# Two buffers for the scattered rows, and a semaphore in place of a drain

**Profile.** One profiled execution on the slowest core, in us unless ns is written; L12 is line 12 of the kernel. 1 busy time (PEld: TensorE's weight loads), 2 busy tenths in 40 slices (PEclk: granted clock), 3 DMA queues, 4 the chain that ended last, 5 costly groups with the idle time before them and its releaser, 6 DMA issues. The chain is left out here.

```text
span 1196.5 us, 27257 instructions
## 1 busy us (share of the span) xinstructions
PE 1012.5 (85%) x8478; PEld 820.8 (69%) x8479; DVE 677.9 (57%) x1802; ACT 537.3 (45%) x1056; POOL 250.1 (21%) x285
## 2 busy tenths in 40 slices
PE   3992799998999998999998318999999999999991
PEld 3881566766666666666665216888888888888881
DVE  3112467867787777787774233555545555555550
ACT  1221467756677776777774103332323323233230
POOL 0002000202222212221111410332322323223232
PEclk9996689979999999999997558999999999999996
DMA  3222011212222222222212241322323223233225
GB/s 39 61 60 74 18 45 54 75 46 72 74 79 79 71 78 74 73 73 73 69 60 61 65 139 37 56 50 41 54 37 54 50 41 54 37 53 54 36 37 155
DMA packets 85302, 73.48 MB, mean 61 GB/s; under 512 B 26780, under 2 KB 82902, under 8 KB 85078
## 3 DMA queue, kind: packets, MB, share of 16 engines
q1 hardware_dynamic: 56438, 52.91, 15.9%
q0 software_dynamic: 19424, 19.01, 9.3%
q10 hardware_dynamic: 9408, 1.15, 0.7%
HBM read 43.08 MB, written 33.98 MB: 64 GB/s over the span
## 5 line engine op out<-in xcount | busy, mean ns | idle before, releaser
L1422 ACT ACTIVATE hg<-ps,b1s 128x256 f32<-128x256 f32 x312 | 122.2, 474 | 297.4 <-PE ps L1563 297.4
L1563 PE MATMUL ps<-xs,ws 128*128 128x256 bf16 x1872 | 215.5, 276 | 21.3 <-issue 15.6
L1563 PEld LDWEIGHTS ps<-xs,ws 128*128 x1872 | 183.4, 99 | 50.3 <-issue 27.0
L1578 PE MATMUL ps<-ws,hs 128*128 x1872 | 210.6, 273 | 0.0
L1578 PEld LDWEIGHTS ps<-ws,hs 128*128 128x128 bf16 x1872 | 183.2, 98 | 20.7
L1524 POOL DMA_INDIRECT acc<-yt,target x78 | 126.2, 1617 | 48.6 <-issue 48.6
L779 POOL DMA_INDIRECT rows<-pay,slot x64 | 77.8, 1215 | 253.4 <-DVE slot L944 224.3
L1465 DVE CAST hs<-hg 128x1024 bf16<-128x1024 f32 x78 | 56.4, 723 | 110.7 <-ACT hg L1422 110.7
L625 ACT ACTIVATE p<-ps 125x752 f32<-125x752 f32 x128 | 101.8, 795 | 35.7 <-PE ps L1107 34.5
L641 ACT ACTIVATE qs<-ps 2x500 fp32r<-2x500 f32 x128 | 74.0, 578 | 51.8 <-PE ps L1139 44.9
L1467 DVE TENSOR_TENSOR hs<-hg,hs 128x1024 bf16<-128x1024 f32 x78 | 95.6, 1225 | 2.7
(11 more groups left out here) (200 smaller groups left out, 1602.9 us busy)
## 6 DMA issues: line engine op xcount, KB each, us to landing
wraw<-in_L_ffn_w SPq DMA_DIRECT2D x128, 128.0 KB
tile_in<-rows SPq DMA_DIRECT2D x39, 272.0 KB, 2.8
h_ln<-acc SPq DMA_DIRECT2D x17, 250.0 KB
acc<-hout SPq DMA_DIRECT2D x16, 250.0 KB
h_new<-acc SPq DMA_DIRECT2D x16, 250.0 KB
acc<-h_new SPq DMA_DIRECT2D x16, 250.0 KB
out<-acc SPq DMA_DIRECT2D x1, 4000.0 KB, 14.6
rows<-p SPq DMA_DIRECT2D x5, 272.0 KB
```

The lines of the kernel that those rows point to most:

```text
L1422: ins = act.activation(hg[u][:, j, :], hidden(j), ACT.Gelu, bias=b1s[:, bass.ds(e, 1), j])
L1563: mm = pe.matmul(hidden(j), w, xs[u][:, c, xp, :], start=n == 0, stop=n == 3 * DC - 1)
L1578: mm = pe.matmul(ps[:, BY + u, t * D:(t + 1) * D], hs[u][:, j, hp, t * 128:(t + 1) * 128], w, start=j == 0 and hp == 0 and wp == 0, stop=j ...
```

**Starting point.**

| what | value |
|---|---|
| median of 3 runs | 1196.72 us (1195.96 to 1198.17) |
| the profiled execution | 1198.32 us, span 1196.5 us |
| TensorE busy (PE) | 1012.5 us, 85% |
| VectorE busy (DVE) | 677.9 us, 57% |
| ScalarE busy (ACT) | 537.3 us, 45% |
| GpSimd busy (POOL) | 250.1 us, 21% |
| four-DMA scatter of `pay`, line 779 | x64, 1215 ns each |

**Reference program.**

```python
def reference(x, ...):
    h = _L0_tok_ref(x, ...)                        # patches of 16 samples -> [16, 250, 256]
    h = h + _L0_attn_ref(_layernorm(h), ...)       # 16 heads of 16, causal, low-rank Q and KV
    h = h + _L0_ffn_ref(_layernorm(h), ...)
    return h

def _L0_ffn_ref(x, router_w, router_b, w1, b1, w2, b2):
    logits = jnp.einsum('bsd,de->bse', x, router_w) + router_b
    probs = jax.nn.softmax(logits, axis=-1)
    topv, topi = jax.lax.top_k(probs, 2)
    gates = jnp.sum(jax.nn.one_hot(topi, 8) * topv[..., None], axis=-2)
    out = jnp.zeros_like(x)
    for e in range(8):
        h = jax.nn.gelu(jnp.einsum('bsd,df->bsf', x, w1[e]) + b1[e], approximate=False)
        y = jnp.einsum('bsf,fd->bsd', h, w2[e]) + b2[e]
        out = out + gates[..., e:e + 1] * y
    return out
```

**Change tried.** The buffer `pay` is split in two, used in turn by even and odd sequences, with a semaphore `slots_ready` for each. `ln2` waits for the scatter of the sequence before the last. The drain in `factors` gives way to a semaphore that the power instruction sets. `place` waits for the scatters before it overwrites the slots. So that the buffer's number is a constant, the loops hold two bodies, and five bodies stand ahead of them instead of three. To make room, small tiles are laid over others that are not in use at the time.

```diff
-        pay = sb("pay", [TT, 2, PW], F32)
+        pay = [sb(f"pay{u}", [TT, 2, PW], F32) for u in range(2)]
...
-                pool.memset(pay[:, :, :], 0.0)
+                for u in range(2):
+                    pool.memset(pay[u][:, :, :], 0.0)
...
-                def ln2(b, first=False):
+                def ln2(b, u, first=False):
                     act.wait_ge(ln2_ready, b + 1)
                     if not first:
 
-                        act.wait_ge(scattered, 64 * b)
-                    normalise(h_new, 1, pay, x2_ready)
+                        act.wait_ge(scattered, 64 * (b - 1))
+                    normalise(h_new, 1, pay[u], x2_ready)
...
-                for b in range(3):
-                    body(b, b, False)
-                with act.Fori(3, LAST) as b:
-                    body(b, 3, False)
-                body(LAST, 3, True)
+                for b in range(5):
+                    body(b, b % 2, b, False)
+                with act.Fori(0, (LAST - 5) // 2) as k:
+                    body(2 * k + 5, 1, 5, False)
+                    body(2 * k + 6, 0, 5, False)
+                body(LAST, LAST % 2, LAST, True)
...
                 def factors(b, k, var_ready, done):
 
                     pool.wait_ge(var_ready, b + 1)
-                    pool.tensor_tensor(rstd[:, k, :], var_e[:, k, :], minus_half[:, :], ALU.pow)
-                    pool.drain()
+                    pool.tensor_tensor(rstd[:, k, :], var_e[:, k, :], minus_half[:, :], ALU.pow
+                                       ).then_inc(rstd_made[k], 1)
+                    pool.wait_ge(rstd_made[k], b + 1)
                     pool.tensor_tensor(shift[:, k, :], less_mean[:, k, :], rstd[:, k, :], ALU.mult).then_inc(done, 1)
 
-                def scatter(placed):
+                def scatter(k, u):
                     pool.wait_ge(ln1_var, 1)
-                    pool.wait_ge(slots_ready, placed)
+                    pool.wait_ge(slots_ready[u], k)
...
-                with pool.Fori(1, LAST - 1) as placed:
-                    factors(placed + 3, 0, ln1_var, ln1_ready)
-                    scatter(placed)
-                    factors(placed, 1, ln2_var, ln2_ready)
+                with pool.Fori(1, (LAST - 1) // 2) as k:
+                    for u in range(2):
+                        factors(2 * k + 2 + u, 0, ln1_var, ln1_ready)
+                        scatter(k, u)
+                        factors(2 * k - 1 + u, 1, ln2_var, ln2_ready)
...
-                def place(b):
+                def place(b, u, first=False):
...
-                    dve.tensor_copy(slot[:, :, :], slotf[:, :, :]).then_inc(slots_ready, 1)
+                    if not first:
+
+                        dve.wait_ge(scattered, 64 * b)
+                    dve.tensor_copy(slot[:, :, :], slotf[:, :, :]).then_inc(slots_ready[u], 1)
```

More of the change, by code:

```diff
@@ L80, in build @@
         identb = sb("identb", [128, 128], BF16)
-        table = sb("table", [1, 2, NTAB], I32)
-        starts = sb("starts", [1, E], I32)
+        wd = sb("wd", [128, DC, 2, 2, LOW], F32)
+        wd_row = wd[0:1, :, :, :, :].rearrange("p c k r l -> p (c k r l)").bitcast(I32)
+        table = wd_row[:, 0:2 * NTAB].rearrange("p (k n) -> p k n", k=2)
+        starts = wd_row[:, 2 * NTAB:2 * NTAB + E]
         count = sb("count", [128, E], F32)
@@ L327, in sb @@
             return own.enter_context(nc.sbuf_tensor(name, shape, dt))
-        wd = sb("wd", [128, DC, 2, 2, LOW], F32)
+        wd = env["wd"]
         wuh = [sb(f"wuh{k}", [128, H // 2, 2, 4, DK], F32R) for k in range(2)]
@@ L343, in attention @@
         ones = sb("ones", [TT, 128], BF16)
-        iota_i = sb("iota_i", [TT, E], I32)
         iota_e = sb("iota_e", [TT, 1, E], F32)
-        tok_i = sb("tok_i", [TT, 2], I32)
         token = sb("token", [TT, 2], F32)
-        reg_i = sb("reg_i", [128, E], I32)
         minus_half = sb("minus_half", [TT, 2], F32)
@@ L367, in attention @@
         mx = sb("mx", [TT, 2, 4], F32)
-        mxt = sb("mxt", [TT, 2, 2, 2, LOW], F32)
+        mxt = sb("mxt", [TT, 2 * LOW + 8], F32)
+        max_cells = mxt[:, 0:2 * LOW].rearrange("p (a c) -> p a c", a=2)[:, :, MAXROW:MAXROW + 8].rearrange(
+            "p a (t r w) -> p t r a w", t=2, r=2)
         p_all = sb("p", [128, 2, 4, BS], F32)
@@ L374, in attention @@
         crow = setup_part[0:1, 3 * D:3 * D + 512].rearrange("p (k n) -> p k n", n=128)
+        free = 3 * D + 512
+        iota_i = setup_part[0:TT, free:free + E].bitcast(I32)
+        reg_i = setup_part[:, free + E:free + 2 * E].bitcast(I32)
+        tok_i = setup_part[0:TT, free + 2 * E:free + 2 * E + 2].bitcast(I32)
         taken = [0]
@@ L401, in attention @@
         x2t = xnt
-        pay = sb("pay", [TT, 2, PW], F32)
+        pay = [sb(f"pay{u}", [TT, 2, PW], F32) for u in range(2)]
         lg = sb("lg", [TT, 2, E], F32)
-        lgx = sb("lgx", [TT, 2, E], F32)
         ex = sb("ex", [TT, 2, E], F32)
@@ L411, in attention @@
         hotb = sb("hotb", [TT, 2, E], BF16)
-        rank = sb("rank", [TT, 2, E], F32)
+        rank = topi[:, :, :].bitcast(F32)
         slotf = sb("slotf", [TT, 2, 2], F32)
@@ L477, in _ @@
                 pool.memset(below[:, :], 1.0)
-                pool.memset(mxt[:, :, :, :, :], 0.0)
+                pool.memset(mxt[:, :], 0.0)
                 pool.memset(v[:, :, :, :], 0.0)
                 pool.memset(minus_half[:, :], -0.5)
-                pool.memset(pay[:, :, :], 0.0)
+                for u in range(2):
+                    pool.memset(pay[u][:, :, :], 0.0)
                 pool.iota(iota_i[:, :], pattern=[[1, E]], base=0, channel_multiplier=0)
@@ L548, in attention @@
         lg_ps, lg_ready, lg_exp, hot_ready, rank_ps, slots_ready = (
-            sem("lg_ps"), sem("lg_ready"), sem("lg_exp"), sem("hot_ready"), sem("rank_ps"), sem("slots_ready"))
+            sem("lg_ps"), sem("lg_ready"), sem("lg_exp"), sem("hot_ready"), sem("rank_ps"), [sem(f"slots_ready{u}") for u in range(2)])
         rank_read = sem("rank_read")
+        rstd_made = [sem(f"rstd_made{k}") for k in range(2)]
         def pad(queue, experts_):
@@ L667, in exp_logits @@
                     act.wait_ge(lg_ready, b + 1)
-                    act.activation(ex[:, :, :], lgx[:, :, :], ACT.Exp).then_inc(lg_exp, 1)
+                    act.activation(ex[:, :, :], ex[:, :, :], ACT.Exp).then_inc(lg_exp, 1)
                 def normalise(h, k, dst, done):
@@ L701, in _, with body @@
                     round_qk(m, m)
-                def body(b, before, last):
+                def body(b, u, before, last):
                     back1, back2 = before > 0, before > 1
@@ L708, in body @@
                         if d == 1 and back2:
-                            ln2(b - 2, before == 2)
+                            ln2(b - 2, u, before < 4)
                         if back1 or d >= 2:
@@ L745, in body @@
                         round_w(b, d)
-                for b in range(3):
-                    body(b, b, False)
-                with act.Fori(3, LAST) as b:
-                    body(b, 3, False)
-                body(LAST, 3, True)
+                for b in range(5):
[4 more added lines that the diff above has]
+                body(LAST, LAST % 2, LAST, True)
                 copy_o(NG * B - 1, NG - 1)
-                ln2(LAST - 1)
+                ln2(LAST - 1, (LAST - 1) % 2)
                 copy_turned(x2_ps, LAST - 1, x2t, x2_turned)
@@ L756, in _ @@
                 exp_logits(LAST - 1)
-                ln2(LAST)
+                ln2(LAST, LAST % 2)
                 copy_turned(x2_ps, LAST, x2t, x2_turned)
@@ L767, in factors @@
                     pool.wait_ge(var_ready, b + 1)
-                    pool.tensor_tensor(rstd[:, k, :], var_e[:, k, :], minus_half[:, :], ALU.pow)
-                    pool.drain()
+                    pool.tensor_tensor(rstd[:, k, :], var_e[:, k, :], minus_half[:, :], ALU.pow
+                                       ).then_inc(rstd_made[k], 1)
+                    pool.wait_ge(rstd_made[k], b + 1)
                     pool.tensor_tensor(shift[:, k, :], less_mean[:, k, :], rstd[:, k, :], ALU.mult).then_inc(done, 1)
-                def scatter(placed):
+                def scatter(k, u):
                     pool.wait_ge(ln1_var, 1)
-                    pool.wait_ge(slots_ready, placed)
+                    pool.wait_ge(slots_ready[u], k)
                     for t in range(2):
-                        for k in range(2):
+                        for c in range(2):
                             pool.indirect_dma_start(
-                                out=rows[:, :], out_offset=bass.IndirectOffsetOnAxis(ap=slot[:, t, k:k + 1], axis=0),
-                                in_=pay[:, t, :], in_offset=None).then_inc(scattered, 16)
+                                out=rows[:, :], out_offset=bass.IndirectOffsetOnAxis(ap=slot[:, t, c:c + 1], axis=0),
+                                in_=pay[u][:, t, :], in_offset=None).then_inc(scattered, 16)
                 for b in range(4):
```

(59 more changed lines are left out.)

**Estimate beforehand.** TensorE, busiest in the attention stage, waits each sequence for normalised rows behind GpSimd's drain. About 5 us from the tail plus 12.5 us elsewhere, less 2 us, gives about 15.5 us: 1181 us, range 1176 to 1188.

**Outcome.** New time over old: 0.9841, so faster.

| | before | after |
|---|---|---|
| median of 8 runs each | 1197.15 us (1195.29 to 1198.54) | 1178.16 us (1174.97 to 1181.18) |
| the profiled execution | 1198.32 us | 1174.40 us |
| span of the profiled execution | 1196.5 us | 1172.5 us |
| TensorE busy (PE) | 1012.5 us | 1002.0 us |

The ratio is 0.9841, with a 95% interval of 0.9824 to 0.9857: faster by 19 us in the medians.

A forecast was written before the change was run, and what follows sets the result against it.

The forecast's parts named there:

- the drain waits for the landing: GpSimd between power and product: the drain waits until scattered rows have landed; product 1.59 us after the power, else 0.15.
- one buffer would only move the wait: ScalarE must not overwrite rows still being scattered; two buffers let it wait for the scatter before the last, long done.
- the semaphore is not held up by the scatter: GpSimd between power and product: the semaphore in the drain's place leaves 0.15 us of each gap; 20 us can go.
- VectorE's new wait: VectorE's wait on the scatter ahead of writing the slots should already be over when it comes; no size given.
- its two gaps: GpSimd's gaps in the tail, one of 2.78 us, where one step waits for the other: about 5 us back in full.
- The other thirteen gaps: GpSimd gaps outside the tail, 15 us: TensorE regains what it really waited, 1.23 of 1.44 us shown, so about 12.5 us.
- the 2 us taken off for the next wait and a memset: Attention stage: some sequences meet ScalarE's or TensorE's own work next, and the second buffer needs a memset; 2 us off.
- The two-body loop as the slower way: Semaphore wait held up like the drain, doubled loop code stalling engines some 0.5 us an iteration: near 1200 us; slower 0.03.

The follow-up runs named there:

- the shorter delay: Changed kernel with one power and one product more on GpSimd ahead of the second layernorm's power, into a spare tile: 1193.30 us.
- the longer delay: Changed kernel with two powers and two products more on GpSimd ahead of the second layernorm's power, into a spare tile: 1227.40 us.

**Why the prediction was right, and where its terms were off.**

**The cause of the gain.** The kernel gained 19 us because the normalised rows of a sequence no longer wait until the rows of the sequence before have landed in HBM, and TensorE, the busiest engine, so no longer waits for them in most sequences: 30.5 us of waiting in 15 waits became 16.1 us in 5. TensorE's granted clock, which with the wait gone stays up after the first scatter of all, gave back 5.1 us more in the trace. Putting the wait for the landing back into the changed kernel, by a single buffer in place of two, gave 1205.88 us instead of 1178.16; the drain put back gave 1231.58 us; and making the rows late by mere work on GpSimd, with no landing waited for, gave 1227.40 us.

**That the drain waits for the landing, and that one buffer would only move the wait: right in the main.** With the semaphore alone in the kernel before, ScalarE waited for the scatter's DMA in place of GpSimd's product, and the time was 1192.79 us, not told apart from before. In one sequence of that run ScalarE, which waits on the scatter's semaphore, went on 3.05 us after the last scatter instruction, and in one of the kernel before the drain had ended 3.29 us after it. The Trainium skill says in "DMA: Bandwidth & Descriptors", section "Two DMAs through the same engine are not ordered", that data has landed once the completion semaphore has its full increment. The trace agrees in so far as these two waits end at nearly the same point. But the wait did not move unshortened: ten sequences of that run took 31.5 to 32.0 us in place of 32.1 to 32.7, since the steps behind the drain were gone from the path, and an eleventh took 42.06 us, since its last scatter instruction stood idle for 3.47 us. In the trace all but the stalled sequence gained 9.5 us together, nearly half of the 21.3 us of the whole change, and the stalled one lost them again.

**That the semaphore is not held up by the scatter, and that VectorE's new wait is over when it comes: right.** The product follows the power by 0.08 us behind scatters too, and VectorE's idle time ahead of writing the slots sums to 1.5 us in ten waits.

**That the tail gives back its two gaps in full, about 5 us: right.** A gap is GpSimd's idle time between the power and the product. The last two intervals, each from the first scatter of one sequence to that of the next, went from 38.62 to 33.24 us together, by 5.38 us.

**The other thirteen gaps, put at 12.5 us, and the 2 us taken off for the next wait and a memset: the total fits, the terms do not.** The sum was 1181 us with a range of 1176 to 1188, and 1178.16 was measured. The terms were sized from the gaps alone, with TensorE at one speed throughout. What was measured in the traces is +7.30 us in the first interval, +12.24 us in nine even sequences (1.36 us each), -4.53 us in two uneven ones, and +0.87 us in the interval ahead of the tail: 15.88 us against the 10.5 us that the two terms left. In the first interval the gap was 1.98 us, but the 2.19 us that TensorE had waited there went with a granted clock of 0.82 over the interval; with the wait gone the clock stayed at 1.00, and 7.30 us came back. Other kernels bear that out: with waits of 1.55 to 2.17 us there, five of them had 0.82 to 0.90 in that interval, and with 1.32 us the one with the shorter delay had 1.00. The Trainium skill says in "TensorE: Matmul & The Clock Gate", section "Part 1: The HAM clock gate (the "warmup" mystery)", that the gate has two settings, 1.2 and 2.4 GHz. The trace agrees: the four transposes of the rows took 0.59 to 0.65 us with the clock up and 1.06 to 1.10 us with it down, and the 0.82 of a stretch averages over both. In the nine even sequences TensorE had waited 7.9 us for the rows, and 12.24 us came back. The next wait, for which the 2 us were taken off, did come: in six of them in a row TensorE's waiting for ScalarE's softmax rows rose from 4.3 to 6.5 us. What gave back more than the wait is not isolated; an estimate of the loops' own part stands below.

**What the sum left out.** The fortieth scatter instruction (each sequence has four) stalled on GpSimd for 3.59 us, TensorE then waited 3.19 us, and that sequence took 35.4 us; the clock was 0.95 there. Its line in the changed kernel's GpSimd timeline:

```profile
516.18 1.19 POOL L788 DMA_INDIRECT rows<-pay,slot  x1 [0.30 <-issue]
520.95 1.19 POOL L788 DMA_INDIRECT rows<-pay,slot  x1 [3.59 <-issue]
```

The kernel before has a gap of 0.31 us at the same instruction. The stall stands at this instruction in all five kernels without the drain and in none of the three with it, so it looks like a price of taking the drain away; by what mechanism is not shown. The other uneven sequence took 33.8 us, also with the clock at 0.95, after TensorE had waited 0.66 us; GpSimd's power came late there, since VectorE's variance did, and why is not shown. Against an even sequence of 31.0 us the two lost 7.1 us, and nothing in the prediction stood for that. Nor did anything stand for the 5.1 us that the first interval gave back beyond its wait and the 4.3 us of the even sequences beyond theirs. That the total came out inside the range is to this extent luck.

**The two-body loop as the slower way: not the mechanism that came.** The prediction feared stalls of 0.5 us an iteration from longer code. A delay of that size did show on GpSimd, whose first scatter instruction of a sequence took 1.75 us in place of 1.26, but in the changed kernel TensorE does not wait for the rows behind it, and no run shows that code length is its reason. What the runs showed is that, where the drain is kept, TensorE comes to the rows sooner in the new loops, 8.6 instead of 9.2 to 9.7 us after the first scatter begins, and the last scatter instruction ends later, 6.2 instead of 5.7 us after it. That makes TensorE's wait 2.0 to 2.4 us, the clock falls behind it, and with the loops as the only part of the change that kernel took 1229.63 us. The danger lay in a half-made change. How much of the gain is the loops' own can be estimated only: with the semaphore alone in the old loops, the ten sequences of 31.5 to 32.0 us hold TensorE waits for the rows of 0.23 to 0.78 us, which leaves 31.2 to 31.3 us, against 31.0 to 31.1 in eight of the nine even sequences of the changed kernel; that is 0.2 us a sequence. Two buffers in the old loops were not tried, since the buffer's number has to be a constant in each body.

**What to carry to other kernels.**

A drain on a queue that has just issued a DMA can be a wait for that DMA; taking it away pays in full only if the next writer of the buffer does not wait for the same landing, so look for that wait first and remove both. Compare two traces sequence by sequence before calling two equal times the same: with the semaphore alone a gain of 9.5 us and one stalled sequence cancelled. Size a wait of the busiest engine by what the engine does after it too: in the changed loops 1.4 us of TensorE's waiting cost 1.1 us a sequence with the clock up, and 1.8 to 2.4 us cost up to 7 where the clock fell. A run that undoes one half of a two-part change tells more than one that undoes all of it: each half here, in the changed loops, is slower than the kernel before (1231.58 us with the drain, 1205.88 us with one buffer).

**What the runs showed of the hardware.**

- TensorE's granted clock fell after some waits on otherwise busy stretches: with the drain put back into the changed kernel after all nine waits of 1.60 to 2.42 us in the loop, with the longer delay after ten of its eleven waits of 1.6 us and more, in the kernel before after none of eleven waits of 0.65 to 1.29 us. The length of one wait does not decide it alone: with one buffer in the changed loops the clock stayed up after a wait of 1.87 us, and in the changed kernel it fell once after a wait of 0.66 us. With the longer delay and the same wait of 1.8 us, a sequence took 32.5 us with the clock up and 33.9 to 37.8 us where it had fallen.
- The fortieth indirect DMA of the scatter stood idle for 3.47 to 3.59 us on GpSimd in all five kernels without the drain, in old loops and new, and in none of the three that drain. Its sequence took 35 to 42 us. What holds it up stays open.
- The first of the four scatter instructions took about 1.75 us in nine or ten sequences of the kernels with the new loops, and 1.26 us in the old loops and in nearly all other sequences, with the same bytes (the very first of all took 1.79 to 1.81 us everywhere). In the changed kernel GpSimd had by then been in its own new loop for four sequences, three of them with 1.26 us, so that loop alone is not the reason. The runs do not show what is.
